# Layer two of a graph network: two chunks of each tile gathered row by row from SyncE's queue in place of GpSimd's

## What was changed

SP fetches the first two chunks (`SIDE = 2`) of every tile but the first. For each it loads the 128 numbers of the source rows into partition 0 of a tile, reads them into registers 16 at a time, and starts one DMA of one row (520 bytes) for each, whose DRAM address comes from the register. Pool leaves those chunks out and counts its own by `by_pool`. TensorE waits for the rows of both in `soften`.

```diff
+        SIDE = 2
+
+        def by_pool(c):
+
+            return c - SIDE * sum(1 for a in START[1:] if a < c)
+
         def landed(m, t):
 
-            return 16 * len(range(m, START[t] + ROWS[t], LANES))
+            return 16 * len(range(m, by_pool(START[t] + ROWS[t]), LANES))
 
+        s_sidx = sem("s_sidx")
+        s_side = sems("s_side_", 2 * SIDE)
...
+            side_idx = upto[:, :].bitcast(I32)
...
+                    def beside(t, k):
+                        c = START[t] + k
+                        sp.dma_start(side_idx[0:1, :], src[c * P:(c + 1) * P].rearrange("(o l) -> o l", o=1)).then_inc(s_sidx, 16)
+                        sp.wait_ge(s_sidx, 16 * ((t - 1) * SIDE + k + 1))
+                        for r in range(0, P, U1):
+                            nodes = nc.values_load_multi_w_load_instructions(
+                                side_idx[0:1, r:r + U1], engines=[mybir.EngineType.SP], min_val=0, max_val=N - 1,
+                                skip_runtime_bounds_check_because="they are numbers of nodes")[1]
+                            for u in range(U1):
+                                sp.dma_start(ring[r + u:r + u + 1, SLOT[t] + k, :], hx[bass.ds(nodes[u], 1), :]
+                                             ).then_inc(s_side[2 * k + t % 2], 16)
...
                         if 1 <= t < TILES - 1:
                             sources(t + 1)
+                        if 1 <= t < TILES:
+                            sp.wait_ge(s_mm, max(1, START[t] + SIDE - 1 - RING + NB))
+                            for k in range(SIDE):
+                                beside(t, k)
...
-                        for r in range(rows_of(t)):
+                        for r in range(SIDE if t else 0, rows_of(t)):
                             c = START[t] + r
+                            nth = by_pool(c)
...
-                            after(pool, s_gath[c % LANES], 16 * (c // LANES))
+                            after(pool, s_gath[nth % LANES], 16 * (nth // LANES))
...
                         for m in range(LANES):
                             pe.wait_ge(s_gath[m], landed(m, t))
+                        if t:
+                            for k in range(SIDE):
+                                pe.wait_ge(s_side[2 * k + t % 2], 16 * P * ((t + 1) // 2))
```

More of the change, by code:

```diff
@@ L1540, in _ @@
                                                     bass.IndirectOffsetOnAxis(gidx[:, t % 2, r:r + 1], 0)
-                                                    ).then_inc(s_gath[c % LANES], 16)
+                                                    ).then_inc(s_gath[nth % LANES], 16)
                     pool.wait_ge(s_bias, 16)
```

## The computation

```python
h = x @ W
a_s, a_d = h @ att_src, h @ att_dst
e = leaky_relu(a_s[src] + a_d[dst], 0.2)
e = exp(e - segment_max(e, dst)[dst])
alpha = e / (segment_sum(e, dst)[dst] + 1e-16)
out = segment_sum(h[src] * alpha[:, None], dst)
x = layernorm(x + out + bias)
```

## Baseline

| what | us |
|---|---|
| median of 3 runs | 8435.96 |
| lowest, highest | 8432.37, 8449.81 |
| the profiled execution, its time | 8433.42 |
| its span in the profile | 8431.6 |
| busy: POOL | 6260.1 (74%) |
| busy: DVE | 5152.4 (61%) |
| busy: PE | 4640.2 (55%) |
| busy: PEld | 3496.7 (41%) |
| busy: ACT | 1206.5 (14%) |

### Its profile

One profiled execution on the slowest core, in us unless ns is written; L12 is line 12 of the kernel. 1 busy time (PEld: TensorE's weight loads), 2 busy tenths in 40 slices (PEclk: granted clock), 3 DMA queues, 4 the chain that ended last, 5 costly groups with the idle time before them and its releaser, 6 DMA issues. The chain is left out here.

```text
span 8431.6 us, 115288 instructions
## 1 busy us (share of the span) xinstructions
PE 4640.2 (55%) x15968; PEld 3496.7 (41%) x15969; DVE 5152.4 (61%) x18818; ACT 1206.5 (14%) x3996; POOL 6260.1 (74%) x6560
## 2 busy tenths in 40 slices
PE   3564656745655655676625645645645654654655
PEld 3343444434444444453404434434433433443444
DVE  7767678577587577563625545645645654654668
ACT  2000000000000000000403113113212212212314
POOL 6777777777777777777677777777777777777774
PEclk7576766666666666665655555555555555555555
DMA  4222222222222222222422222222222222222232
GB/s 140 52 55 52 52 55 53 53 54 53 53 55 52 53 52 52 52 53 52 109 52 55 55 56 55 55 56 55 55 56 55 55 56 55 55 56 55 55 69 71
DMA packets 329360, 491.74 MB, mean 58 GB/s; under 512 B 113405, under 2 KB 225358, under 8 KB 328762
## 3 DMA queue, kind: packets, MB, share of 16 engines
q0 software_dynamic: 206336, 419.71, 21.4%
q1 hardware_dynamic: 109768, 62.24, 2.7%
q10 hardware_dynamic: 12914, 6.40, 0.3%
HBM read 456.73 MB, written 31.19 MB: 58 GB/s over the span
## 5 line engine op out<-in xcount | busy, mean ns | idle before, releaser
L546 POOL DMA_INDIRECT ring<-yt,gidx x3125 | 2991.9, 957 | 966.3 <-issue 442.2
L1539 POOL DMA_INDIRECT ring<-hx,gidx x3125 | 2958.3, 947 | 955.2 <-issue 741.2
L1171 PE MATMUL ps_bank<-ring,oh 128*128 x7788 | 2166.2, 421 | 1357.3 <-DVE oh L901 849.3
L1171 PEld LDWEIGHTS ps_bank<-ring,oh 128*128 128x128 f32 x7788 | 1645.1, 271 | 1879.7 <-issue 1813.5
L1723 PE MATMUL ps_a<-ring,oh 128*128 x6444 | 1990.2, 486 | 364.6 <-DVE oh L1976 201.7
L1723 PEld LDWEIGHTS ps_a<-ring,oh 128*128 128x128 f32 x6444 | 1582.4, 306 | 772.5 <-issue 606.4
L901 DVE TENSOR_SCALAR oh<-iota_row,dloc 128x128 f32<-128x128 f32 x3894 | 1162.8, 299 | 615.5 <-issue 544.8
L908 DVE TENSOR_TENSOR y<-y,ps_bank 128x128 f32 x3894 | 1116.9, 287 | 591.9 <-PE ps_bank L1171 499.1
L1983 DVE SCALAR_TENSOR_TENSOR acc<-acc,fade,ps_a 128x130 f32 x3152 | 1102.2, 350 | 155.8 <-PE ps_a L1723 30.0
L1976 DVE TENSOR_SCALAR oh<-iota_row,dloc 128x128 f32<-128x128 f32 x3222 | 998.1, 310 | 271.7 <-PE ps_a L1723 224.6
L1598 ACT ACTIVATE ring<-ring,wcol 128x129 f32<-128x129 f32 x3125 | 918.3, 388 | 0.8
(11 more groups left out here) (287 smaller groups left out, 2179.1 us busy)
## 6 DMA issues: line engine op xcount, KB each, us to landing
ring<-yt,gidx POOLq DMA_INDIRECT x3125
ring<-hx,gidx POOLq DMA_INDIRECT x3125
hx<-ring SPq DMA_DIRECT2D x25, 260.0 KB
ring<-hx SPq DMA_DIRECT2D x25, 260.0 KB
yt<-y SPq DMA_DIRECT2D x25, 256.0 KB, 2.9
x_dram<-ring SPq DMA_DIRECT2D x25, 256.0 KB, 2.3
ring<-x_dram SPq DMA_DIRECT2D x25, 256.0 KB, 5.7
xs<-in_x SPq DMA_DIRECT2D x24, 256.0 KB, 4.4
```

Source lines behind the costliest of these rows:

```text
L546: pool.indirect_dma_start(ring[:, c % RING0, :], None, yt, bass.IndirectOffsetOnAxis(gidx[:, k % 2, at:at + 1], 0)).then_inc(s_get[c % LAN ...
L1171: pe.matmul(ps_a[u % BUF0][:, :], oh[:, u % BUF0, :], ring[:, bass.ds(slot, 1), :].rearrange("p o f -> p (o f)"), start=True, stop=True).t ...
L1539: pool.indirect_dma_start(ring[:, (c + OFF) % RING, :], None, hx, bass.IndirectOffsetOnAxis(gidx[:, t % 2, r:r + 1], 0)).then_inc(s_gath[c ...
```

## Measured

Change in run time: -0.71%.

The changed kernel takes 8375.94 us, the median of 4 runs (8373.24 to 8388.96), beside 8435.90 us for the kernel before, now also of 4 runs. The ratio is 0.9929 with a 95% interval of 0.9912 to 0.9946: 60 us or 0.7% faster. The profiled execution is the slowest of the four (8388.96 us, span 8387.2), so its absolute ends lie some 13 us late.

What follows compares the result with a forecast made beforehand. Pool's gathers were taken to bound layer two at 1.251 us a chunk, with SP's added work hidden. Leaving out 48 saves 60 us: 8436 - 60 = 8376 us, range 8362 to 8620 us.

Steps and rivals of the forecast that it cites:

- Pool bounds layer two, 1.251 us a gather: Layer two: Pool's gathers set the pace at 1.251 us a chunk; 48 fewer take 60 us off the end.
- SP has room, 0.44 to 0.50 us a row and 115 to 128 us a tile: SP's queue, each tile: fetching 256 rows takes 115 to 128 us and fits in the about 152 us available.
- the issue of a one-row transfer: SP's queue, each row: issuing a one-row transfer takes 0.27 us.
- the load of its number: SP, each row: loading the row's number from SBUF into a register takes about 0.07 us.
- the address from a register: SP, each row: address arithmetic in registers takes 0.1 to 0.15 us, an estimate of two steps.
- The case for slower, SP over its limit: SP's queue: register-addressed rows cost over 0.58 us; at 0.7 us the end comes 650 us later, about 9080; chance 0.28.
- The rows lie in the ring some 60 us before Pool ends the tile: Ring, each tile: SP's fetched rows have landed some 60 us before Pool finishes its gathers.
- The sum, 8376 us: Whole kernel: 8436 us less 60 us for the gathers taken from Pool gives 8376 us.

## Looking back

### Why the prediction was right, and what it did not see

The main cause: Pool's own time for an indirect gather sets the pace of layer two, and the change takes 48 of 3125 gathers from it. With one chunk a tile on SP the kernel became 30 us faster, with two 60 us (8435.90 to 8375.94), so 1.25 us for each gather left out. With the same gathers left out and SP's work cut to one plain transfer a chunk (which brings other rows) the ratio to the kernel before was 0.9928 for 0.9929: what SP does in exchange costs nothing that the times can resolve, which is down to about 19 us.

**Pool bounds layer two, 1.251 us a gather: held.** The span of layer two's gathers fell by 30.0 us with one chunk a tile left out, by 51.5 in the changed kernel's one profile and by 61.5 with plain transfers, and TensorE's wait for the last gathers of its tiles by 29.5, 51.8 (over the 24 tiles that wait for Pool in both kernels) and 62.1. A full tile went from 160 to 157.8 us, 126 gathers for 128. The Trainium skill (DMA: Bandwidth & Descriptors, Issuing engines are not separate DMA queues) says that DMAs begun on several engines run on the same 16 DMA engines, and that this saves only the sequencer's time to begin them, "usually small relative to the DMA itself". That only the time to begin them is saved agrees with this case, 1.25 us for each gather; that both queues end on the same 16 engines no run here shows. That it is small is not so here: Pool spends 1.25 us on each gather of 128 rows, one after the other, while the DMA engines are busy 26% of the time (25 to 26% in the kernel before), so the issue is the pace. The changed kernel over one tile:

```profile
core 0: us, PE busy (x) PEld busy (x) DVE busy (x) ACT busy (x) POOL busy (x), PEclk, DMA share, GB/s
6350.00:6510.00 160.00, 88.85 (x287) 69.08 (x286) 87.66 (x314) 41.13 (x142) 120.99 (x128) 0.50 0.26 57
```

**SP has room, 0.44 to 0.50 us a row and 115 to 128 us a tile: it has, at the upper edge.** A row took 0.496 us of SP. The rows of a tile with the loads of their numbers took 130.0 us, just over the range (whose lower end should be 113, 256 times 0.44), and with the tables SP was occupied for 137.8 of a tile's 157.8 us. Term by term: the issue of a one-row transfer was put at 0.27 us and is 0.299 (measured with constant addresses), the load of its number at 0.07 and is 0.077, the address from a register at 0.10 to 0.15 and is 0.12. The two loads of 128 numbers into SBUF, called short, hold SP for some 1.5 us each.

**The case for slower, SP over its limit: real, and one chunk away.** With three chunks a tile on SP the kernel took 9426 us, 981 us more than the kernel before on the same chip. SP then had 197.5 us of work for a tile that Pool could gather in 156, and TensorE waited 2016.8 us for SP's rows. Slower had a chance of 0.28 because a row at 0.58 us would have been enough; the row came out 0.08 us under that. The price put on that case, 27 us in each of 24 tiles or 650 us, is too low for its own 187 us of SP a tile: the two short tiles take Pool 140 and 106 us, so they lose 47 and 81, and the sum is about 720. The measured slowdown bears this out: 22 full tiles at 37.5 us and the short ones at 57.5 and 91 make 974 us, for 981.

**The rows lie in the ring some 60 us before Pool ends the tile: true of most tiles, not of all.** In a full tile SP issued its last row some 75 us before TensorE took up the tile. The first of these tiles has less, 16 us, as SP starts only after the first matmul. And the last tile has 85 chunks, not 128: Pool needs only 83 gathers, 104 us, while SP's 256 rows take as long as ever. The changed kernel's SP and Pool there:

```profile
8144.97 0.22 SPq L1526 DMA_DIRECT2D wslot<-tabs  x1
8145.24 0.24 SPq L1527 DMA_DIRECT2D wblock<-tabs  x1
...
L1565 POOL DMA_INDIRECT ring<-hx,gidx x124: 941/947/1132, 7989.3 to 8144.0; - x124
```

SP is through its rows at 8144.86 us, 0.9 us after Pool began its last gather, and the chain of waits of this stretch runs through SP's loads of the numbers and the table behind them, not through Pool:

```profile
8137.09 1.23 SPq L1498
8145.24 1.36 DMA wblock<-tabs
8147.03 0.81 PE ps_p L1701 x2
...
8150.47 0.47 PE ps_s L1729
```

It costs next to nothing: TensorE took up the last tile 6.4 us after Pool began its last gather (8150.4 and 8144.0), where it was 6.6 us in the kernel before and 6.6 with one plain transfer a chunk. But the two were level there by chance of the numbers. A limit worked out for the full tile was not the tightest one.

**The sum, 8376 us: as measured, 8375.94.** That it is so near owes something to luck, as the runs of one kernel lie up to 17 us apart. What stays open is a cost of the 6144 small transfers, which the times cannot resolve below about 19 us. The profiles hint at one: layer two's 3077 gathers span 3858.0 us in the changed kernel and 3857.8 with one-row transfers from constant addresses, for 3848.0 with plain transfers. Against it, layer one's gathers, over before the first small transfer, are 7.1 us longer as well in the first of these, though only 1.6 in the second.

### What to carry to other kernels

Where an engine's own issue of indirect gathers sets the pace, move a few of them to a queue that stands idle: each was worth here the issue time that it had on the busy one (1.25 us), and nothing more, up to the point where the other queue fills. Work that point out first, per tile and for the shortest tile too: the helper needed 65 us for a chunk that Pool issued in 1.25, so of 128 chunks it could take two, and a third turned 0.7% faster into 11.6% slower. Past its limit the helper's queue, which also carries the tables of the next tile, set the length of every tile: 197.5 us in place of 160, short tiles too.

### What the runs showed of the hardware

- A one-row transfer of 520 bytes holds SP 0.299 us with a constant address and 0.496 us with an address from a register: 0.077 us for loading the number (1.227 us for 16) and 0.12 us for the address, of which the two register instructions account for 37 + 29 ns.
- The record of the issue itself was no longer with a register's address: 225 ns in the median, 252 ns with a constant one. It is the pitch between the rows that grew, from 0.299 to about 0.42 us without the loads of the numbers.
- Pool's indirect DMAs had a median of 944 ns in both layers in the profiles of the kernel before, of the one with one chunk a tile on SP and of the one with plain transfers, and of 946 or 947 ns in both layers with 6144 or 9216 one-row transfers; over 3077 of them 3 ns are 9 us. As layer one has it too, before any one-row transfer, their traffic is not its cause there; whether the execution or the program is, the runs do not show. A stage that the change does not touch is the first thing to compare.
